# A two-layer graph network on one core: more rows fetched by SyncE, and another order and more slots in the last stage

**Profile.** How to read it: one execution, slowest core, us unless ns; L and a number is a source line. 1 busy time by engine, 2 the same in 40 slices (tenths; PEclk the granted TensorE clock), 3 DMA queues, 4 the chain that set the end, 5 groups by cost and what they waited for, 6 DMA issues and landing times.

```text
span 2091.9 us, 60998 instructions
## 1 busy us (share of the span) xinstructions
PE 1530.3 (73%) x22006; PEld 1241.6 (59%) x22006; DVE 1283.7 (61%) x3584; ACT 856.5 (41%) x2162; POOL 1496.2 (72%) x1589
## 2 busy tenths in 40 slices
PE   4776566666576667767777787778788878888786
PEld 3554444544465556556665665666666667776685
DVE  8876555755566565576555665565755657566244
ACT  4554343533344344444444344343543434344111
POOL 6777777777777777777777777777777777777510
PEclk8888778887788888888888989899988989999898
DMA  5544433443434454454444444554444544554792
GB/s 130 153 146 146 145 123 109 137 133 126 131 92 141 150 155 127 147 158 141 119 136 139 137 132 150 146 151 116 126 138 119 140 129 121 171 172 149 258 356 70
DMA packets 190196, 301.53 MB, mean 144 GB/s; under 512 B 65654, under 2 KB 121899, under 8 KB 183759
## 3 DMA queue, kind: packets, MB, share of 16 engines
q1 hardware_dynamic: 93832, 168.05, 22.8%
q0 software_dynamic: 50112, 51.41, 12.6%
q10 hardware_dynamic: 45959, 78.20, 12.4%
HBM read 188.19 MB, written 109.32 MB: 142 GB/s over the span
## 4 chain that ended last, share of the span: by engine, by line
POOL 55%; issue 23%; PE 14%; DVE 4%; DMA 2%; ACT 2%; ACTq 1%; POOLq 0%; DVEq 0%; SPq 0%
POOL gathered_rows L721 55%; PE coefs_ps L1252 2%; DMA gathered_rows<-in_x,idx 1%; PE coefs_ps L1219 1%; PE node_ps L1141 1%; PE types_ps L1141 1%; PE sums_ps L1141 1%; PE sums_ps L1230 1%; PE dense_ps L1141 1%; PE sums_ps L1176 1%; PE sums_ps L1282 1%; PE sums_ps L1164 1%; PE node_ps L1252 1%; PE dense_ps L1252 1%; PE sums_ps L1252 1%
## 5 line engine op out<-in xcount | busy, mean ns | idle before, releaser
L721 POOL DMA_INDIRECT gathered_rows<-in_x,idx x1559 | 1476.5, 947 | 480.6 <-issue 470.5
L1164 PE MATMUL sums_ps<-gathered_rows,chunk_factors 128*32 128x64 f32 x3118 | 99.5, 255 | 431.5 <-DMA gathered_rows<-in_x,idx 219.6
L1719 DVE TENSOR_TENSOR first_room<-first_room,dve_ps 128x1024 bf16<-128x1024 bf16 x585 | 364.7, 677 | 0.0
L1164 PEld LDWEIGHTS sums_ps<-gathered_rows,chunk_factors 128*32 128x32 f32 x3118 | 63.8, 125 | 447.3 <-DMA gathered_rows<-in_x,idx 223.0
L941 ACT COPY room<-dense_ps 128x294 f32 x390 | 169.0, 433 | 309.0 <-PE dense_ps L1141 257.6
L1741 DVE TENSOR_TENSOR dve_ps<-coefs_ps,edges 128x32 f32<-128x32 f32 x196 | 38.5, 196 | 349.2 <-PE coefs_ps L1127 349.1
L871 ACT COPY parts<-sums_ps 128x128 f32<-128x128 f32 x196 | 52.2, 266 | 488.1 <-PE sums_ps L1164 474.8
L941 ACT COPY room<-node_ps 128x294 f32 x390 | 169.0, 433 | 170.3 <-PE node_ps L1141 63.0
L1141 PE MATMUL dense_ps<-first_room 128*128 128x245 bf16 x1170 | 219.7, 302 | 25.8 <-DVE first_room L1719 25.3
L1713 DVE TENSOR_TENSOR first_room<-dve_ps,first_room 128x1960 bf16<-128x1960 f16 (+2 forms) x260 | 238.4, 937 | 0.0
L1141 PE MATMUL sums_ps<-first_room 128*128 128x245 bf16 (+1 forms) x1170 | 234.6, 313 | 0.0
(11 more groups left out here) (297 smaller groups left out, 2530.1 us busy)
## 6 DMA issues: line engine op xcount, KB each, us to landing
acc_room<-block_table ACTq DMA_DIRECT2D x189, 374.5 KB
block_table<-room SPq DMA_DIRECT2D x11, 2621.5 KB
type_rows<-in_edge_type SPq DMA_DIRECT2D x260, 96.0 KB
gathered_rows<-in_x,idx POOLq DMA_INDIRECT x1559
first_room<-block_table SPq DMA_DIRECT2D x56, 374.5 KB, 5.5
block_table<-room SPq DMA_DIRECT2D x9, 2247.0 KB
block_table<-room SPq DMA_DIRECT2D x9, 1872.5 KB
block_table<-room SPq DMA_DIRECT2D x10, 1498.0 KB
```

The source lines that it names most:

```text
L721: pool.indirect_dma_start(gathered_rows[:, s, j, 0:D], None, rows, bass.IndirectOffsetOnAxis(ap=idx[:, s, j:j + 1], axis=0)).then_inc(rows ...
L1164: last = nc.tensor.matmul(parts_ps[lane:lane + LANE, D * k:D * k + D], chunk_factors[:, q, c, :], rows, start=True, stop=True)
L1719: last = nc.vector.tensor_tensor(lo_hot[:, w, q0:q1, :, :], lo_hot[:, 2, q0:q1, :, :], part_of_weights(w), ALU.mult)
```

**Timings so far.**

| what | before |
|---|---|
| median of 3 runs | 2098.6 us (2092.48 to 2099.23) |
| the profiled execution | 2093.76 us, its span 2091.9 us |
| TensorE matmul busy | 1530.3 us (73%) |
| VectorE busy | 1283.7 us (61%) |
| ScalarE busy | 856.5 us (41%) |
| GpSimd busy | 1496.2 us (72%) |
| mean granted TensorE clock | 0.865 |
| chain that ended last, by engine | GpSimd 55%, issue 23%, TensorE 14%, VectorE 4% |

**Task.**

```python
x = layernorm(x + relu(segment_sum(einsum('ei,bio,eb->eo', x[src], weight, w_comp[edge_type]) * edge_weight, dst) + bias))
# second layer: edge weights divided by their sum at each destination, plus a loop at each node
h = x @ W
x = layernorm(x + segment_sum(norm[:, None] * h[src], dst) + b)
```

**Change tried.** SyncE fetches the last chunk of every second iteration, from iteration 3 to iteration 63 (31 chunks by the expressions below, in place of 4), 64 rows in each iteration, into one of two buffers. The last stage gets 28 slots in place of 20: eight are cut from `room`, the buffer of the blocks, and wait for the stores of the last blocks. SyncE issues the loads of the first 20 slots ahead of the store of the last partial sum, in place of the first 6. Six units are visited between the last two groups of first-layer sums of TensorE and VectorE, and one more before the tail's. The tail chunks and the four overflow nodes of the second layer are added after unit 20 of the last round, in place of at the end and after unit 16. The blocks from 57 on are put in an order of their own, behind the others.

```diff
-FETCHES = 4
-FETCH_UNTIL = TURNED_AT[1] + 2
+FETCHES = 2
+FETCH_UNTIL = ITERS - 1
+FETCH_SEMS = 4
 FETCHED = [i for i in range(FETCHES, FETCH_UNTIL) if i % FETCHES == FETCHES - 1]
-FETCHED_ROWS = (24, 40, 32, 32)
+FETCHED_ROWS = (64, 64)
...
-    for b in apart(range(ITERS)):
+    for b in apart(range(TURNED_AT[-1])) + apart(range(TURNED_AT[-1], ITERS)):
...
-LATE_FIRST = 2
-TURN_AT = LATE_AT + 10
+LATE_FIRST = 6
+LATE_SECOND = 7
+TURN_AT = REST_AT
-OVER_AT = 16
+OVER_AT = 20
...
-        fetched_rows = sb("fetched_rows", [P, D])
+        fetched_rows = sb("fetched_rows", [P, 2, D])
...
+        n_dense_slots = len(slots)
+        room_at = [at for at in range(TILES * D, 2 * BLK - SLOT + 1, SLOT)]
+        room_at = [at for at in room_at if at >= BLK] + [at for at in room_at if at < BLK]
+        slots += [room[:, at:at + SLOT] for at in room_at]
...
+            elif v < n_dense_slots:
+
+                queue.wait_ge(dense_summed, ALL_HOTS)
             else:
-
-                queue.wait_ge(dense_summed, ALL_HOTS)
+                held = range(ITERS - 2, ITERS) if room_at[v - n_dense_slots] < BLK else range(ITERS - 2, ITERS - 1)
+                queue.wait_ge(block_applied, held[-1] + 1)
+                for of in held:
+                    queue.wait_ge(blocks_stored[of % 2], 16 * (of // 2 + 1) + 16)
...
-                if v == 0 and n:
-                    sp.wait_ge(rows_read, FETCHED[n - 1] * U + U + FREE)
+                if v == 0 and n >= 2:
+                    sp.wait_ge(rows_read, FETCHED[n - 2] * U + U + FREE)
...
-                at = BEGUN[-1] + n_early_slots
+                at = BEGUN[-1] + n_dense_slots
                 for u in range(BEGUN[-1], at):
                     load_unit(sp, u)
                 store_partial(ITERS - 1, ITERS - 1)
...
                 look_up_coefs(ITERS * U, 0, TAIL, U)
-                for s in range(1, U):
-                    sum_rows(ITERS - 1, s, s % 2)
-                    place(ITERS - 1, s, s % 2)
+                sum_rows(ITERS - 1, 1, 1)
+                place(ITERS - 1, 1, 1)
+                for u in range(LATE_AT, LATE_AT + LATE_FIRST):
+                    visit_late(u)
+                sum_rows(ITERS - 1, 2, 0)
+                place(ITERS - 1, 2, 0)
+                for u in range(LATE_AT + LATE_FIRST, LATE_AT + LATE_SECOND):
+                    visit_late(u)
                 sum_parts(ITERS * U, 0, 1, ITERS * WHOLE + 16 * TAIL, TAIL, U)
                 place_parts(ITERS * U, 1, TAIL, U)
-                for u in range(LATE_AT, LATE_AT + LATE_FIRST):
-                    visit_late(u)
...
                     if u - REST_AT == OVER_AT:
                         sum_over()
+                        sum_tail()
...
-                bank = dense_ps[len(UNITS) % BANKS]
-                pe.wait_ge(tail_gathered, 16 * TAIL)
-                pe.wait_ge(tail_weighed, 1)
-                pe.wait_ge(unit_added, len(UNITS) - BANKS + 1)
-                for c in range(TAIL):
-                    last = nc.tensor.matmul(bank[0:D, 0:WIN], gathered_rows[:, 0, c, 1:D + 1], tail_factors[:, c, :],
-                                            start=(c == 0), stop=(c == TAIL - 1))
-                last.then_inc(tail_summed, 1)
                 transform_near(BATCHES - 1)
```

More of the change, by code:

```diff
@@ L112, in apart @@
 def apart(blocks):
-    return [b for m in range(0, len(blocks), 4) for b in (m + 1, m + 3, m, m + 2) if b < len(blocks)]
+    return [blocks[n] for m in range(0, len(blocks), 4) for n in (m + 1, m + 3, m, m + 2) if n < len(blocks)]
 def plan_visits():
@@ L369, in gnn_two_layers @@
         over_sums = coefs_ps[0:D, 0:OVER]
+        tail_sums = partial_ps[0:D, 0:WIN]
         y_ps = [window_ps, parts_ps]
@@ L403, in gnn_two_layers @@
         bytes_listed = sem("bytes_listed")
-        rows_fetched = [sem(f"rows_fetched{r}") for r in range(2)]
+        rows_fetched = [sem(f"rows_fetched{r}") for r in range(FETCH_SEMS)]
         types_hot = sem("types_hot")
@@ L613, in fetch_rows @@
                     for p, at in zip(range(r, end), found):
-                        sp.dma_start(fetched_rows[p:p + 1, :].bitcast(u8), x_bytes[:, bass.ds(at, D * 4)]).then_inc(rows_fetched[n % 2], 16)
+                        sp.dma_start(fetched_rows[p:p + 1, n % 2, :].bitcast(u8), x_bytes[:, bass.ds(at, D * 4)]).then_inc(rows_fetched[n % FETCH_SEMS], 16)
             x_bytes = x.rearrange("(a n) f -> a (n f)", a=1).bitcast(u8)
@@ L1157, in sum_parts @@
                 if fetched is not None:
-                    pe.wait_ge(rows_fetched[fetched % 2], (fetched // 2 + 1) * P * 16)
+                    pe.wait_ge(rows_fetched[fetched % FETCH_SEMS], (fetched // FETCH_SEMS + 1) * P * 16)
                 pe.wait_ge(factors_ready, step + 2)
@@ L1162, in sum_parts @@
                     lane, k = c % QUAD * LANE, c // QUAD
-                    rows = fetched_rows[:, :] if fetched is not None and c == chunks - 1 else gathered_rows[:, s, c, 0:D]
+                    rows = fetched_rows[:, fetched % 2, :] if fetched is not None and c == chunks - 1 else gathered_rows[:, s, c, 0:D]
                     last = nc.tensor.matmul(parts_ps[lane:lane + LANE, D * k:D * k + D], chunk_factors[:, q, c, :],
@@ L1188, in sum_over, with sum_tail @@
                 last.then_inc(over_summed, 1)
+            def sum_tail():
+                pe.wait_ge(tail_gathered, 16 * TAIL)
+                pe.wait_ge(tail_weighed, 1)
+                for c in range(TAIL):
+                    last = nc.tensor.matmul(tail_sums, gathered_rows[:, 0, c, 1:D + 1], tail_factors[:, c, :],
+                                            start=(c == 0), stop=(c == TAIL - 1))
+                last.then_inc(tail_summed, 1)
             def sum_group(layer, step, s, q, use, chunks, count):
@@ L1272, in transform_near @@
                     pe.wait_ge(self_added, 2 * BATCHES)
-                    pe.wait_ge(over_added, OVER)
+                    pe.wait_ge(tail_added, 1)
                 if b < BATCHES - 1:
@@ L1276, in transform_near @@
                 else:
-                    pe.wait_ge(tail_added, 1)
+                    pe.wait_ge(unit_added, len(UNITS))
                 if b >= 2:
@@ L1353, in _ @@
                 look_up_coefs(ITERS * U, 0, TAIL, U)
-                for s in range(1, U):
-                    sum_rows(ITERS - 1, s, s % 2)
-                    place(ITERS - 1, s, s % 2)
+                sum_rows(ITERS - 1, 1, 1)
[6 more added lines that the diff above has]
+                    visit_late(u)
                 sum_parts(ITERS * U, 0, 1, ITERS * WHOLE + 16 * TAIL, TAIL, U)
                 place_parts(ITERS * U, 1, TAIL, U)
-                for u in range(LATE_AT, LATE_AT + LATE_FIRST):
-                    visit_late(u)
                 pe.wait_ge(window_added, ALL_SUMMED)
                 transform(0, BATCHES - 1, window_ps)
-                for u in range(LATE_AT + LATE_FIRST, TURN_AT):
+                for u in range(LATE_AT + LATE_SECOND, TURN_AT):
                     visit_late(u)
@@ L2003, in add_over @@
                     dve.wait_ge(over_summed, 1)
+                    dve.wait_ge(tail_summed, 1)
                     dve.wait_ge(unit_added, u)
@@ L2009, in add_over, with add_tail @@
                                                 ALU.add).then_inc(over_added, 1)
+                def add_tail():
+                    node = dve.value_load(base_int[0:1, ITERS * U:ITERS * U + 1], min_val=0, max_val=N)
+                    dve.wait_ge(over_added, OVER)
+                    nc.vector.tensor_tensor(acc1[0:D, bass.ds(node, WIN)], acc1[0:D, bass.ds(node, WIN)], tail_sums,
+                                            ALU.add).then_inc(tail_added, 1)
                 def take_of(step):
@@ L2063, in _ @@
                 back(ITERS - 1, 1)
-                back(ITERS - 1, 2)
-                add_window(0, ITERS * U, ITERS * U, 0, U)
                 for u in range(LATE_AT, LATE_AT + LATE_FIRST):
                     add_late(u)
+                back(ITERS - 1, 2)
+                for u in range(LATE_AT + LATE_FIRST, LATE_AT + LATE_SECOND):
+                    add_late(u)
+                add_window(0, ITERS * U, ITERS * U, 0, U)
                 take_x1(BATCHES - 1, window_ps)
                 begin_norm(0, BATCHES - 1)
-                for u in range(LATE_AT + LATE_FIRST, LATE_AT + LATE_FIRST + 2):
+                for u in range(LATE_AT + LATE_SECOND, LATE_AT + LATE_SECOND + 2):
                     add_late(u)
                 end_norm(0, BATCHES - 1)
-                for u in range(LATE_AT + LATE_FIRST + 2, len(UNITS)):
+                for u in range(LATE_AT + LATE_SECOND + 2, len(UNITS)):
                     n = u - REST_AT
@@ L2078, in _ @@
                     if n == OVER_AT + 1:
-                        dve.wait_ge(over_added, OVER)
+                        dve.wait_ge(tail_added, 1)
                     add_late(u)
@@ L2082, in _ @@
                         add_over(u + 1)
+                        add_tail()
```

**After the run.** Slower: a run takes 8.4% more time than it did.

The kernel with the change takes 2272.24 us (median of 8 runs, 2270.25 to 2280.67) against 2098.06 us: a ratio of 1.084, 95% interval 1.0822 to 1.0858. It is 174 us slower, where 38 us faster was forecast. The profiled execution has a span of 2268.6 us and a mean granted TensorE clock of 0.826 (before 0.865).

What follows compares the result with a forecast made beforehand. The prediction took GpSimd's gathers to bound the kernel up to 1963 us, with the last stage following the last gather. It summed 33.7 - 2 + 4 + 3 = about 39 us, so 2098.6 - 39 = 2060 us, range 2046 to 2085 us.

Steps and rivals of the forecast that it cites:

- The gathers pace the kernel before at 1.25 us apiece: Up to 1963 us, GpSimd's 1559 gathers set the pace; taking away 27 saves 33.7 us if SyncE and TensorE keep up.
- SyncE needs 28 us an iteration: SyncE's work per iteration, rows, type loads and stores together, was put at 28 us, below the gathers' new pace of 29.4 us.
- The type loads and the stretch to the first row: Part of SyncE's iteration before its row fetches, put at 3.1 us (464.31 to 467.42).
- The 64 rows: SyncE's row fetches in each iteration, put at 24.1 us from 32 rows issued in 12.05 us, 0.377 us a row.
- The stores to the next type load: Two stores in SyncE's iteration, put at some 0.8 us, an estimate.
- the chance of slower: Chance given to the changed kernel being slower than before: 0.06, against 0.91 for faster by over 0.3%.
- The way to the other side: Single-row issues slow in denser traffic, SyncE needs 31 us an iteration, TensorE is held back: about 2150 us; slower had chance 0.06.
- TensorE would lose 2 us of the gain near the end: TensorE, busy 88 of 100 us near the end, has less room, so 2 us of the gathers' gain is lost.
- The last stage would bring 7 us: After the last gather: about 4 us from five more late units, 3 us from loading ahead and moving the tail's sum.
- More slots bring no more bandwidth: Until 2040 us the DMA engines were full (share 1.01, 358 GB/s), so loading ahead mends only what follows, about 3 us.

**Why the prediction was wrong.**

The main cause: SyncE can't issue that much. With the loads of their addresses it pays 0.39 us for each of 64 one-row DMAs, 25.1 us an iteration, and with the type loads and the stores 32.2 us, more than the 29.4 us that the gathers of an iteration take. So SyncE sets the pace in place of GpSimd from iteration 2 to 63. Its waits for others between 200 and 2000 us fell from 1,409 to 32 us. With the same bytes brought by one DMA in place of 64 the kernel took 2068.0 us against 2272.2 us; with 60 issues for the 64 rows it took 2214.2 us, 58 us less than with 64; with 43 rows an iteration in place of 64, and a chunk fetched in every third iteration, the change was a gain, 2085.5 us against 2097.3 us.

Point by point:

- The gathers pace the kernel before at 1.25 us apiece, and 27 fewer are worth 33.7 us. Right: with the 64 rows brought by one DMA, the kernel was 35.5 us faster than the same kernel with the four old fetched chunks (2068.0 against 2103.5 us), and its last gather started 35.4 us earlier.
- SyncE needs 28 us an iteration, just below 29.4 us. This is the step that failed. It needed 32.2 us, and the excess over 29.4 us was paid in every iteration. Three terms were too small. The type loads and the stretch to the first row were put at 3.1 us, read from an iteration in which SyncE had been idle before; issued within about 1 us of the store of a block they took 5.2 to 6.1 us (the four type loads alone 3.8 to 4.0 us, not 1.8). Even in the kernel before, the iteration ahead of the one read took 4.2 us. The 64 rows were put at 24.1 us and took 25.1: the 12.05 us of 32 rows, measured from the first row's DMA, hold one register load, so twice that holds two, but 64 rows hold three, of 1.25 us each. The stores to the next type load were put at 0.8 us and took 0.9 to 1.9 us.
- A margin of 1.4 us in a sum of 28 us, made of scaled terms and estimates, was treated as near certain: the chance of slower was put at 0.06. The way to the other side was named correctly, SyncE as the one that paces, with 31 us an iteration and 2150 us. Its time was still too low, and its reason didn't hold: it had the single-row issues slow down in denser traffic, but one took 0.228 us (median) in both kernels. The third register load and the slower type loads were what the sum of 28 us left out. A small excess is paid in all 62 iterations: their mean was 32.5 us, 2.5 us above the old 30.0 us, which gives 155 us of the 163.6 us by which the last gather moved.
- TensorE would lose 2 us of the gain near the end. With the 64 rows brought by one DMA nothing of the 33.7 us was missing; but 2 us are less than the interval of that run (4 us to either side), so the term is neither shown nor refuted.
- The last stage would bring 7 us. It cost 4 us by the ratio, 6 us by the medians (the changed last stage alone: 2103.5 us against 2097.3 us, ratio 1.002). The rest of its changes came near the forecast sum: with 20 slots in place of 28 the stage was 6 to 7 us faster than before (ratio 0.9968). Which of them brought that isn't separated; with 28 slots, moving the tail's sum and the overflow nodes' back to their old places made no difference (ratio 1.0019). "More slots bring no more bandwidth" was right too, but it was taken to mean that they are harmless. The eight slots cost 11 us. With them the DMA engines stay full while the last node values are stored, the store's first reader starts 12.4 us after it and not 5.5 us, and TensorE waits 6.7 us for what is gathered from it; behind the wait its mean granted clock is 0.66 for 10 us, against 1.00. The 11 us are measured; that the loads are what slows the store is argued from the DMA share, 1.03 against 0.85.
- In the change itself the last stage ran from the last gather to the end in 142.1 us, against 129.0 us before and 136.0 us in the kernel with the changed last stage and the four old fetched chunks. The 6.1 us above the latter come with the fetches and aren't separated further, as the last gather is no longer what TensorE waits for there.

The Trainium skill, "DMA: Bandwidth & Descriptors", in "Issuing engines are not separate DMA queues", says that the DMAs of all issuing engines share the same 16 engines and interleave. That the store's first reader came 12.4 us after it among more unit loads, and 5.5 us after it among fewer, agrees. The same section calls the sequencer's time to initiate a DMA "usually small relative to the DMA itself"; how long a row of 256 bytes took to land isn't in the trace, so that ratio isn't shown here. What the runs show is that small issues add up on one engine: 0.228 us each, 0.39 us with the loads of their addresses, and 64 of them in an iteration paced the whole kernel.

**What to carry to other kernels.**

Moving work to an idle engine turns on whether its whole loop, with the new work in it, is shorter than the loop that paces now. Take each term from an iteration in which the engine is as busy as it will be, and give the slow side a fair chance when the margin is a few per cent, for an excess is paid in every iteration. More loads in flight aren't free when the DMA engines are already full: look for the small transfer on the critical path that will stand among them.

**What the runs showed of the hardware that I had not expected.**

- A one-row DMA at an address from a register took 0.228 us to issue, 0.257 us with its register move; with the loads of the addresses it came to 0.39 us a row. A load of 16 addresses took 1.25 us, but 3.5 us where the groups began at row 43 or 86. Starts at rows 24, 40 and 56 in the kernel before stayed at or below 1.32 us, so it isn't every start off a multiple of 16. The reason is open: no run varied the start by itself.
- Four type loads took 1.8 to 2.9 us where SyncE had been idle for 9 us or more, and 3.8 to 4.0 us within about 1 us of the 0.42 us issue of a large store. Over all 260 of them the median of one was 0.44 us in the kernel before and 0.90 us in the changed one. What was issued just before them may be the reason; it wasn't isolated.
- Eight more buffers for prefetch made a stage slower, by 11 us of 2098, without any change in what is computed or in what order.
